# Turning the weighed sums: 32x32 blocks on VectorE in place of a ScalarE copy and TensorE transposes

## The chip, the cores and the metric

One core of a Trainium2 chip runs the whole kernel. The metric is the device time of one execution in microseconds, the median of three runs. Traces come from the hardware profiler.

## The reference, cut to what matters

64 sequences of 128 tokens (width 128) pass, each with its own context of 77 tokens, through a chain of layers: two light attention layers with one wide head each, then four attentions of 16 heads with head width 8, an 8-expert MoE between them, layer norms, and a feed-forward layer. The change touches the 16-head attentions only. Each computes, per sequence and head:

```
scores = q @ k.T / sqrt(8)                # 128 queries x 77 or 128 keys
attn   = softmax(scores)
out    = attn @ v                         # 128 queries x 8
out    = concat over heads -> [128, 128]
result = out @ out_w.T + out_b
```

## The kernel before, in words

**Tiling.** Sequences go in groups of four (GROUP), 16 groups. A pass of the main loop works on several groups at once, each at another stage, so that the layers of one group run beside the MoE of another; the first three passes and the last three are written out, 13 run in a loop. An attention m has 16 heads in four tiles of four heads (TILES, SLOTS); its unit of work is a couple, two heads for four sequences. Four attentions in the order CROSS2, CROSS3, SELF2, SELF3 (77, 77, 128, 128 keys; the last is causal and adds mask matmuls) give 32 units in a pass.

**One unit.** PE writes scores by query into two PSUM banks (L1293). DVE takes the negative maximum of each row into smax (L977). After a tile's two units PE turns smax (L1345) into bank Z, ACT copies it to m_sb (L758), and a DMA puts it beside q. Five units later PE writes the scores by key with the maximum folded in (L1315, its matmuls zipped with those of the current unit's scores by query), and ACT takes their exponential into probs (L763). One unit later "weigh" (L1363): PE multiplies probs with the values. Its result is written so that the 32 partitions of sequence b hold one head's 8 weighed sums and, in the ninth, the softmax's denominator; a tile's four heads fill the 512 columns of bank O.

**What happens to O.** After a tile's second unit ACT copies O to o_sb (phase "copy", L768). Two units later (OUT_LAG) comes the phase "back": PE turns o_sb by four 128x128 transposes into bank Z (L1376), and DVE takes the reciprocals of the denominators (L984) and multiplies (L986) into o_norm, with tokens on the partitions and (sequence, feature) on the free axis. When all four tiles are there, the phase "norm" turns o_norm by PE (L1132), ACT adds the value bias into feat (L733), and "sum" projects it (L1392).

**Who waits for whom.** A score group needs both banks by query and both by key free: smax and probs of the unit before. The next tile's first weigh needs O free, which is the semaphore o_sb. Z is shared by L1345 and L1376: L1345 waits until DVE has read the last turned tile (o_norm).

**Order.** Each engine has its own order of phases, a string of letters (TURNS) that mixes the heavy stream (MoE experts, attention units), the light stream (norms, projections, residuals), the layers and the inputs. Every heavy phase has a place in every engine's string, also where that engine has nothing to do in it. So "copy" has a place in DVE's order before any work is in it. Around the end of a pass that order is, for DVE:

```
... weigh2_1 copy2_0 back0_3 n32_turn ffn_in ffn_out n33_norm n33_hat result norm0 sum0 caq_norm
ctx_exp ctx_elu max2_3 turned2_3 weigh2_2 turned2_4 weigh2_3 copy2_1 back2_0 caq_hat turned2_5
weigh2_4 turned2_6 weigh2_5 copy2_2 back2_1 turned2_7 weigh2_6 weigh2_7 copy2_3 back2_2 ...
```

(kind, attention, unit or tile). For PE it is `weigh2_3 copy2_1 back2_0 turned2_5 weigh2_4 turned2_6 weigh2_5 copy2_2 back2_1 turned2_7 weigh2_6 caq_turn weigh2_7 copy2_3 back2_2 proj1 query1 back2_3 value1`.

Of the kernel before, what the change touches and what calls it, by code (L numbers as in the profile page):

```python
# [58 lines left out]
OUT_LAG = 2  # L59

# [99 lines left out]
def alone(stream):  # L160
    for _ in stream:
# [11 lines left out]
           o_sb=TILES, o_t=TILES, o_rden=TILES, o_norm=TILES, proj=3, proj_sb=3, low=2, dup=2,  # L173
# [19 lines left out]
def build(nc, a, out, steps):  # L193
    with ExitStack() as ctx:
# [127 lines left out]
        class Attention:  # L322
            def __init__(self, m):
                keys = TILES * GROUP * KEYS[m]
                self.k_wide = sb(f"k_int{m}", [P, keys + T - KEYS[m]], F16)
                self.k_int = self.k_wide[:, 0:keys].rearrange("p (j k) -> p j k", j=TILES)
                self.q_int = sb(f"q_int{m}", [P, TILES, N], F16)
                self.v_wide = sb(f"values{m}", [P, GROUP, HEADS * VC + VW - VC])
                self.v = self.v_wide[:, :, 0:HEADS * VC].rearrange("p b (h d) -> p b h d", h=HEADS)
                self.o_norm = sb(f"o_norm{m}", [P, GROUP, D])  # L330
# [15 lines left out]
        o_rden = [sb(f"o_rden{i}", [P, SLOTS, GROUP]) for i in range(2)]  # L346
# [92 lines left out]
        def rows_of(i):  # L439
            return slice(VW * i, VW * i + VW)  # L440
# [211 lines left out]
        def _(act):  # L652
# [76 lines left out]
            def together(r, m):  # L729
                g = r.sums[m]  # L730
                yield f"norm{m}"
                act.wait_ge(S["on_t"], at(g, "on_t"))
                act.activation(feat[:], X[0][:], ACT.Identity, bias=col(f"bv{m}")).then_inc(S["on_sb"], 1)  # L733

            def heavy(r):
# [15 lines left out]
                for phase, kind, m, h in heads_of(PASS):  # L751
# [8 lines left out]
                    elif kind == "turned":  # L760
                        yield phase
                        act.wait_ge(S["scores_t"], at(g, "scores_t", h + 1))
                        act.activation(probs[h % 2][0:nk], by_key[0:nk], ACT.Exp, scale=DH ** -0.5)\  # L763
                            .then_inc(S["probs"], 1)
                    elif kind == "copy":
                        yield phase
                        act.wait_ge(S["pv"], at(g, "pv", 2 * (h + 1)))
                        act.activation(o_sb[h % 2][:], O[:], ACT.Copy).then_inc(S["o_sb"], 1)  # L768
# [58 lines left out]
        def _(dve):  # L827
# [124 lines left out]
            def heavy(r):  # L952
# [15 lines left out]
                for phase, kind, m, h in heads_of(PASS):  # L968
# [3 lines left out]
                    if kind == "score":  # L972
# [5 lines left out]
                            .then_inc(S["smax"], 1)  # L978
                    elif kind == "back":
                        yield phase  # L980
                        j, x = h, att[m]
                        o_t = Z[:].rearrange("q (i b r) -> q i b r", i=SLOTS, r=VW)
                        dve.wait_ge(S["o_t"], at(g, "o_t", j + 1))
                        dve.reciprocal(o_rden[j % 2][:], o_t[:, :, :, DH]).then_inc(S["o_rden"], 1)  # L984
                        dve.wait_ge(S["o_rden"], at(g, "o_rden", j + 1))
                        dve.tensor_tensor(x.o_norm[:, :, rows_of(j)].rearrange("q b (i d) -> q i b d", d=DH),  # L986
                                          o_t[:, :, :, 0:DH],
                                          o_rden[j % 2][:].unsqueeze(3).broadcast_to([P, SLOTS, GROUP, DH]),
# [140 lines left out]
        def _(pe):  # L1129
# [5 lines left out]
            def layers(r):  # L1135
                g = r.n
                yield "ctx_turn"
                if not g.first:
                    pe.wait_ge(S["o_sb"], at(r.heads[None], "o_sb"))
                    pe.wait_ge(S["o_norm"], at(r.heads[None], "o_norm"))  # L1140
# [94 lines left out]
            def heavy(r):  # L1235

                a_free, b_free, o_free, z_free = [None, None], [None, None], None, None
                if r.f or r.t:
# [3 lines left out]
                    o_free, z_free = ("o_sb", p, TILES), ("o_norm", p, TILES)  # L1242
# [80 lines left out]
                for phase, kind, m, h in heads_of(PASS):  # L1323
# [45 lines left out]
                    elif kind == "back":  # L1369
                        yield phase  # L1370
                        pe.wait_ge(S["o_sb"], at(g, "o_sb", h + 1))
                        if z_free:
                            sem, p, count = z_free
                            pe.wait_ge(S[sem], at(p, sem, count))
                        for i in range(SLOTS):
                            last = pe.transpose(Z[:, i * T:(i + 1) * T], o_sb[h % 2][:, i * T:(i + 1) * T], ident[:])  # L1376
                        last.then_inc(S["o_t"], 1)
                        z_free = ("o_norm", g, h + 1)
# [202 lines left out]
```

## Time and profile before

| | |
|---|---|
| median of 3 runs | 2893.44 us (2888.07 to 2897.74) |
| the profiled execution | 2895.61 us, its span 2893.7 us |
| PE, DVE, ACT, POOL busy | 85%, 54%, 55%, 19% of the span |
| mean granted TensorE clock | 0.925 |
| DMA | 29 GB/s on the mean |

PE is TensorE's matmuls, PEld its weight loads, DVE VectorE, ACT ScalarE, POOL GpSimd, SP SyncE. A "PE MATMUL" duration is that of one pipelined matmul; a row of the timeline merges several and gives the time they take together. "[0.31 <-DVE o_norm L986]" says that the engine stood idle for 0.31 us and what released it. The granted clock is a share of 2.4 GHz; in a stretch it is 1.00 or 0.50 (1.2 GHz), or a mean of both. Times in the trace count from the start of the span.

### The profile page before, as it was taken

The numbers are of one execution on the slowest core, as the hardware profiler recorded it, in microseconds if no ns is written. First come the engines' busy times: TensorE is split into PE (matmuls) and PEld (weight loads), VectorE is DVE, ScalarE is ACT, GpSimd is POOL, SyncE is SP. The second block draws the span as 40 slices with busy tenths as digits, with TensorE's granted clock in tenths as the row PEclk, the third lists the DMA queues.
The fourth block names the chain that finished last, engine by engine and source line by source line (L and its number), as shares of the span: only waits on it lengthen the run. The fifth ranks groups of instructions, "written<-read, shape, count | busy, mean of one in ns | idle before, by whom it ended". The sixth has DMA issues, their size and how long they took to land. (4 is left out here: it accounts for less than half of the span.)

```text
span 2893.7 us, 72843 instructions
## 1 busy us (share of the span) xinstructions
PE 2450.4 (85%) x28224; PEld 1706.0 (59%) x28224; DVE 1572.3 (54%) x4577; ACT 1590.1 (55%) x2443; POOL 558.9 (19%) x726
## 2 busy tenths in 40 slices
PE   3647889898989889898989989898988989898975
PEld 2434656575756656575656657575665657564643
DVE  3253546656474656656474655647375665635232
ACT  1325555656666665656665655656556565644442
POOL 3111112221222222221122222121122222121111
PEclk9568889999999999999999999998999999997976
DMA  2100011101010111111020110101011110110000
GB/s 110 33 16 19 16 34 28 33 19 32 23 43 23 28 35 32 28 23 32 23 43 23 28 33 23 32 21 41 23 30 36 28 33 19 32 28 17 17 20 16
DMA packets 103791, 84.85 MB, mean 29 GB/s; under 512 B 15000, under 2 KB 102681, under 8 KB 102937
## 3 DMA queue, kind: packets, MB, share of 16 engines
q1 hardware_dynamic: 103449, 79.91, 11.8%
q8 instruction: 261, 4.28, 0.6%
q14 instruction: 81, 0.66, 0.1%
HBM read 14.21 MB, written 4.19 MB: 6 GB/s over the span
## 5 line engine op out<-in xcount | busy, mean ns | idle before, releaser
L977 DVE TENSOR_REDUCE smax<-by_query_banks 128x8 f32<-128x616 f32 (+1 forms) x512 | 516.1, 1008 | 304.9 <-PE by_query_banks L1293 302.5
L763 ACT ACTIVATE probs<-by_key_banks 77x1024 f32<-77x1024 f32 (+1 forms) x512 | 518.7, 1013 | 216.1 <-PE by_key_banks L1315 213.9
L1230 PEld LDWEIGHTS by_key_banks<-moe_w,hid 128*128 128x128 f32 x4096 | 478.2, 192 | 21.0 <-issue 7.2
L1230 PE MATMUL by_key_banks<-moe_w,hid 128*128 128x128 f32 x4096 | 483.4, 275 | 0.0
L745 ACT ACTIVATE hid<-by_query_banks,cols 128x512 f32<-128x512 f32 x512 | 337.5, 687 | 260.4 <-PE by_query_banks L1221 258.9
L1363 PE MATMUL weighed_bank<-probs,values 128*32 128x128 f32 x8192 | 356.3, 296 | 3.1 <-ACT probs L763 2.2
L1293 PE MATMUL by_query_banks<-k_int,q_int 32*128 32x128 f16 (+1 forms) x4096 | 197.4, 219 | 143.4 <-DVE smax L977 100.8
L1293 PEld LDWEIGHTS by_query_banks<-k_int,q_int 32*128 32x128 f16 x4096 | 117.6, 98 | 311.8 <-issue 203.5
L1363 PEld LDWEIGHTS weighed_bank<-probs,values 128*32 128x32 f32 x8192 | 206.8, 115 | 92.6 <-issue 40.7
L1219 PE MATMUL by_query_banks<-moe_hi,moe_w_hi 128*128 128x512 f16 x512 | 199.6, 390 | 60.9 <-issue 45.1
L1315 PE MATMUL by_key_banks<-q_int,k_int 32*128 32x128 f16 x4096 | 218.1, 229 | 6.3 <-ACT probs L763 6.0
L529 POOL TENSOR_TENSOR light_var_eps<-light_mean_var,ln_eps 128x4 f32<-128x4 f32 x96 | 26.9, 280 | 994.8 <-DVE light_mean_var L834 994.8
L758 ACT ACTIVATE m_sb<-turned_bank 16x128 f16<-16x128 f32 x256 | 68.0, 266 | 263.6 <-PE turned_bank L1345 262.0
L1220 PE MATMUL by_query_banks<-moe_lo,moe_w_hi 128*128 128x512 f16 x512 | 199.4, 389 | 0.0
L1221 PE MATMUL by_query_banks<-moe_hi,moe_w_lo 128*128 128x512 f16 x512 | 199.1, 389 | 0.0
L1376 PE MATMUL turned_bank<-ident,o_sb 128*128 128x128 f32 x1024 | 172.5, 293 | 8.0 <-DVE o_norm L986 8.0
L965 DVE SCALAR_TENSOR_TENSOR x_s<-by_key_banks,gates,x_s 128x128 f32<-128x128 f32 x512 | 143.5, 342 | 48.2 <-PE by_key_banks L1230 46.6
L768 ACT ACTIVATE o_sb<-weighed_bank 128x512 f32<-128x512 f32 x256 | 151.1, 590 | 8.1 <-PE weighed_bank L1363 7.8
L655 ACT ACTIVATE feat<-light_bank,cols 128x512 f32<-128x512 f32 x80 | 62.2, 777 | 168.7 <-PE light_bank L1132 166.8
L1315 PEld LDWEIGHTS by_key_banks<-q_int,k_int 32*128 32x128 f16 x4096 | 124.0, 97 | 50.8 <-issue 43.9
L1376 PEld LDWEIGHTS turned_bank<-ident,o_sb 128*128 128x128 f32 x1024 | 113.8, 145 | 64.2 <-issue 59.3
L529 POOL TENSOR_TENSOR layers_var_eps<-layers_mean_var,ln_eps 128x4 f32<-128x4 f32 x32 | 6.5, 202 | 719.2 <-DVE layers_mean_var L834 719.2
(232 smaller groups left out, 3897.9 us busy)
## 6 DMA issues: line engine op xcount, KB each, us to landing
q_int<-q_nat SPq DMA_DIRECT2D x256, 128.0 KB, 2.7
k_int<-k_nat SPq DMA_DIRECT2D x128, 128.0 KB, 2.7
k_int<-k_nat SPq DMA_DIRECT2D x128, 77.0 KB, 2.3
x_tok<-in_x SPq DMA_DIRECT2D x17, 256.0 KB, 3.0
q_int<-m_sb SPq DMA_DIRECT2D x256, 4.0 KB
out<-res SPq DMA_DIRECT2D x16, 256.0 KB, 2.3
ctx_tok<-in_ctx SPq DMA_DIRECT2D x17, 154.0 KB
hid<-in_moe_w SPq DMA_DIRECT2D x1, 2048.0 KB
```

The costliest lines, as they stand in the source:

```text
L745: act.activation(hidden[e % 2][:, c, :], A[c % 2], ACT.Gelu, bias=col(f"moe_b1_{e}_{c}")).then_inc(S["gelu"], 1)
L763: act.activation(probs[h % 2][0:nk], by_key[0:nk], ACT.Exp, scale=DH ** -0.5)\
L768: act.activation(o_sb[h % 2][:], O[:], ACT.Copy).then_inc(S["o_sb"], 1)
L977: dve.tensor_reduce(smax[h // 2 % 2][:, pair, :], scores, AX.X, ALU.max, negate=True)\
L1219: pe.matmul(A[c % 2], moe_w1[0][:, e, c, :], moe_hi[:], start=True, stop=False)
L1220: pe.matmul(A[c % 2], moe_w1[0][:, e, c, :], moe_lo[:], start=False, stop=False)
L1221: pe.matmul(A[c % 2], moe_w1[1][:, e, c, :], moe_hi[:], start=False, stop=True)\
L1230: last = pe.matmul(B[e % 2][:, seq_tok(b)], hidden[e % 2][:, c, seq_tok(b)], moe_w2[:, e, c, :], start=(c == 0), stop=(c == CHUNKS - 1))
L1293: done = pe.matmul(A[k][:, seq_keys(b, nk)], x.q_int[rows_of(i), j, seq_tok(b)], x.k_int[rows_of(i), j, seq_keys(b, nk)], start=not CAUSAL ...
L1315: done = pe.matmul(B[k][:, seq_tok(b)], x.k_wide[rows_of(i), at_keys:at_keys + T], x.q_int[rows_of(i), j, seq_tok(b)], start=not CAUSAL[m] ...
L1363: last = pe.matmul(O[VW * b:VW * b + VW, i * T:(i + 1) * T], x.v_wide[:, b, at_head:at_head + VW], probs[h % 2][:, k, seq_tok(b)], start=T ...
L1376: last = pe.transpose(Z[:, i * T:(i + 1) * T], o_sb[h % 2][:, i * T:(i + 1) * T], ident[:])
```

## The change

VectorE's transpose turns 32x32 blocks where they lie: block (partitions 32b.., columns 32c..) is turned within itself. O has, for sequence b, 32 rows of one head's results and 128 tokens per head. Turned by blocks straight from the bank, o_sb has partition 32b + t for token t of each quarter q of a sequence's tokens, and columns (head, quarter, result). "Back" then reads o_sb itself; PE has no part in it. o_norm gets quarters of tokens where it had sequences, and the copy of its turned form to feat puts the blocks back in order. The phases keep their places in all orders; "copy" gets its work on DVE in place of ACT.

```diff
+QUARTERS = 4
 PER = dict(...
-           o_sb=TILES, o_t=TILES, o_rden=TILES, o_norm=TILES, ...
+           o_sb=TILES, o_rden=TILES, o_norm=TILES, ...
-                self.o_norm = sb(f"o_norm{m}", [P, GROUP, D])
+                self.o_norm = sb(f"o_norm{m}", [P, QUARTERS, D])
-        o_rden = [sb(f"o_rden{i}", [P, SLOTS, GROUP]) for i in range(2)]
+        o_rden = [sb(f"o_rden{i}", [P, SLOTS, QUARTERS]) for i in range(2)]
 # ACT, together
-                act.activation(feat[:], X[0][:], ACT.Identity, bias=col(f"bv{m}")).then_inc(S["on_sb"], 1)
+                act.activation(feat[:].rearrange("f (b q t) -> f q b t", b=GROUP, q=QUARTERS),
+                               X[0][:].rearrange("f (q b t) -> f q b t", b=GROUP, q=QUARTERS), ACT.Identity,
+                               bias=col(f"bv{m}")).then_inc(S["on_sb"], 1)
 # ACT, heavy
-                    elif kind == "copy":
-                        yield phase
-                        act.wait_ge(S["pv"], at(g, "pv", 2 * (h + 1)))
-                        act.activation(o_sb[h % 2][:], O[:], ACT.Copy).then_inc(S["o_sb"], 1)
 # DVE, heavy
+                    elif kind == "copy":
+                        yield phase
+                        if not (g.first and h < 2):
+                            dve.wait_ge(S["o_norm"], at(g, "o_norm", h - 1))
+                        dve.wait_ge(S["pv"], at(g, "pv", 2 * (h + 1)))
+                        dve.transpose(o_sb[h % 2][:], O[:]).then_inc(S["o_sb"], 1)
                     elif kind == "back":
-                        o_t = Z[:].rearrange("q (i b r) -> q i b r", i=SLOTS, r=VW)
-                        dve.wait_ge(S["o_t"], at(g, "o_t", j + 1))
+                        o_t = o_sb[j % 2][:].rearrange("p (i q r) -> p i q r", i=SLOTS, r=VW)
+                        dve.wait_ge(S["o_sb"], at(g, "o_sb", j + 1))
 # PE, layers and heavy: what frees Z
-                    pe.wait_ge(S["o_norm"], at(r.heads[None], "o_norm"))
+                    pe.wait_ge(S["m_sb"], at(r.heads[None], "m_sb"))
-                    o_free, z_free = ("o_sb", p, TILES), ("o_norm", p, TILES)
+                    o_free, z_free = ("o_sb", p, TILES), ("m_sb", p, TILES)
 # PE, heavy
-                    elif kind == "back":
-                        yield phase
-                        pe.wait_ge(S["o_sb"], at(g, "o_sb", h + 1))
-                        if z_free:
-                            sem, p, count = z_free
-                            pe.wait_ge(S[sem], at(p, sem, count))
-                        for i in range(SLOTS):
-                            last = pe.transpose(Z[:, i * T:(i + 1) * T], o_sb[h % 2][:, i * T:(i + 1) * T], ident[:])
-                        last.then_inc(S["o_t"], 1)
-                        z_free = ("o_norm", g, h + 1)
```

## Rows read from the trace of the kernel before

**Rows 1.** The page, part 1: busy us, share of the span, instructions of each engine.
```profile
PE 2450.4 (85%) x28224; PEld 1706.0 (59%) x28224; DVE 1572.3 (54%) x4577; ACT 1590.1 (55%) x2443; POOL 558.9 (19%) x726
```

**Rows 2.** Groups by shape: busy us, mean ns of one, idle before and its releaser.
```profile
L977 DVE TENSOR_REDUCE smax<-by_query_banks 128x8 f32<-128x1024 f32 x256 | 312.2, 1219 | 141.9 <-PE by_query_banks L1293 140.1
...
L977 DVE TENSOR_REDUCE smax<-by_query_banks 128x8 f32<-128x616 f32 x256 | 204.0, 797 | 163.0 <-PE by_query_banks L1293 162.4
...
L1376 PE MATMUL turned_bank<-ident,o_sb 128*128 128x128 f32 x1024 | 172.5, 293 | 8.0 <-DVE o_norm L986 8.0
L768 ACT ACTIVATE o_sb<-weighed_bank 128x512 f32<-128x512 f32 x256 | 151.1, 590 | 8.1 <-PE weighed_bank L1363 7.8
...
L899 DVE COPY p<-turned_bank 128x512 f32<-128x512 f32 x16 | 11.1, 692 | 18.3 <-PE turned_bank L1132 18.3
```

**Rows 3.** Stretches of one pass: length; PE, PEld, DVE, ACT, POOL busy (count); clock; DMA.
```profile
1475.40:1499.40 24.00, 21.03 (x438) 13.46 (x438) 15.11 (x26) 19.23 (x30) 2.50 (x3) 1.00 0.19 41
1499.40:1524.20 24.80, 20.39 (x395) 12.09 (x390) 22.16 (x69) 15.42 (x24) 2.43 (x4) 1.00 0.22 46
1524.20:1532.80 8.60, 8.60 (x94) 4.19 (x97) 3.42 (x6) 6.10 (x9) 2.55 (x2) 1.00 0.01 2
1532.80:1556.40 23.60, 19.53 (x261) 13.86 (x261) 12.16 (x40) 12.72 (x17) 10.20 (x11) 1.00 0.11 26
```

**Rows 4.** In order of time, first stretch: start, us, engine, line, what, [idle before].
```profile
1487.21 0.21 PE L1293 MATMUL by_query_banks<-k_int,q_int 32*128 32x77 f16 x2
...
1487.55 0.64 PE L1363 MATMUL weighed_bank<-probs,values 128*32 128x128 f32 x16
1487.62 0.80 DVE L977 TENSOR_REDUCE smax<-by_query_banks 128x8 f32<-128x616 f32 x1 [0.70 <-PE by_query_banks L1293]
1487.66 1.02 ACT L763 ACTIVATE probs<-by_key_banks 77x1024 f32<-77x1024 f32 x1 [0.61 <-PE by_key_banks L1315]
1488.12 0.66 PE L1376 MATMUL turned_bank<-ident,o_sb 128*128 128x128 f32 x4
...
1488.83 0.21 PE L1293 MATMUL by_query_banks<-k_int,q_int 32*128 32x77 f16 x2
...
1489.55 0.27 PE L1345 MATMUL turned_bank<-ident,smax 128*16 128x128 f32 x1 [0.31 <-DVE o_norm L986]
...
1491.32 0.21 PE L1293 MATMUL by_query_banks<-k_int,q_int 32*128 32x77 f16 x2
```

**Rows 5.** In order of time, second stretch, DVE's instructions.
```profile
1499.90 1.23 DVE L977 TENSOR_REDUCE smax<-by_query_banks 128x8 f32<-128x1024 f32 x1 [0.21 <-PE by_query_banks L1293]
...
1501.07 0.26 DVE L984 RECIPROCAL o_rden<-turned_bank 128x16 f32<-128x16 f32 x1
1501.36 0.29 DVE L986 TENSOR_TENSOR o_norm<-turned_bank,o_rden 128x128 f32<-128x128 f32 x1
1501.62 1.23 DVE L977 TENSOR_REDUCE smax<-by_query_banks 128x8 f32<-128x1024 f32 x1
1502.77 0.86 DVE L830 BATCH_NORM_STATS2 light_stats<-x_moe 128x6 f32<-128x128 f32 x4
...
1504.07 1.19 DVE L977 TENSOR_REDUCE smax<-by_query_banks 128x8 f32<-128x1024 f32 x1
...
1508.50 1.23 DVE L977 TENSOR_REDUCE smax<-by_query_banks 128x8 f32<-128x1024 f32 x1 [0.49 <-PE by_query_banks L1293]
```

**Rows 6.** In order of time, the tail of the pass and the loop's turn.
```profile
1543.62 0.64 PE L1363 MATMUL weighed_bank<-probs,values 128*32 128x128 f32 x16
...
1544.67 1.29 DVE L861 SCALAR_TENSOR_TENSOR ctx_phi<-ctx_phi,ctx_tok 77x512 f32<-77x512 f32 x1
...
1545.89 0.24 DVE L984 RECIPROCAL o_rden<-turned_bank 128x16 f32<-128x16 f32 x1
...
1556.37 0.44 PE L1219 MATMUL by_query_banks<-moe_hi,moe_w_hi 128*128 128x512 f16 x1 [3.23 <-issue]
```

**Rows 7.** A stretch right after the loop's turn, columns as in Rows 3.
```profile
1556.60:1560.00 3.40, 3.40 (x16) 2.10 (x15) 0.00 (x0) 1.37 (x2) 0.00 (x0) 0.50 0.69 146
```

More of the change, by code:

```diff
@@ L172 @@
 PER = dict(scores=COUPLES, smax=COUPLES, m_t=TILES, m_sb=TILES, scores_t=COUPLES, probs=COUPLES, pv=COUPLES,
-           o_sb=TILES, o_t=TILES, o_rden=TILES, o_norm=TILES, proj=3, proj_sb=3, low=2, dup=2,
+           o_sb=TILES, o_rden=TILES, o_norm=TILES, proj=3, proj_sb=3, low=2, dup=2,
            on_t=1, on_sb=1, attn=1, attn_sum=1, ln=9, rs=2, turn=1, feat=1)
@@ L981, in heavy @@
                         j, x = h, att[m]
-                        o_t = Z[:].rearrange("q (i b r) -> q i b r", i=SLOTS, r=VW)
-                        dve.wait_ge(S["o_t"], at(g, "o_t", j + 1))
+                        o_t = o_sb[j % 2][:].rearrange("p (i q r) -> p i q r", i=SLOTS, r=VW)
+                        dve.wait_ge(S["o_sb"], at(g, "o_sb", j + 1))
                         dve.reciprocal(o_rden[j % 2][:], o_t[:, :, :, DH]).then_inc(S["o_rden"], 1)
                         dve.wait_ge(S["o_rden"], at(g, "o_rden", j + 1))
-                        dve.tensor_tensor(x.o_norm[:, :, rows_of(j)].rearrange("q b (i d) -> q i b d", d=DH),
+                        dve.tensor_tensor(x.o_norm[:, :, rows_of(j)].rearrange("p q (i d) -> p i q d", d=DH),
                                           o_t[:, :, :, 0:DH],
-                                          o_rden[j % 2][:].unsqueeze(3).broadcast_to([P, SLOTS, GROUP, DH]),
+                                          o_rden[j % 2][:].unsqueeze(3).broadcast_to([P, SLOTS, QUARTERS, DH]),
                                           ALU.mult).then_inc(S["o_norm"], 1)
```

## The prediction

> **What bounds the kernel now.** I read the page's busy shares first, then the groups of instructions, then the busy times by stretch of one pass of the loop, then the instructions in order of time. The shares name TensorE, busy 85%, with VectorE at 54% and ScalarE at 55% [rows 1]. Taken alone they say: take work from TensorE, give it to VectorE, gain. The stretches say something else [rows 3]. They cover the attention half of one pass. In the first (reduces over 77 keys, mostly) PE is busy 21.03 of 24.00 us and DVE 15.11. In the second (reduces over 128 keys, with layer norms and gate arithmetic on DVE) DVE is busy 22.16 of 24.80 us and PE 20.39. There the reader should see that DVE goes from one instruction to the next, and that what idles it is the hand-over smax, scores, smax, as in the 0.49 us ahead of the reduce at 1508.50 [rows 5]. Third, PE runs without a gap (8.60 of 8.60). Fourth, the tail, PE has 19.53 of 23.60, and 3.23 us of the rest is the loop's turn [rows 6]. So PE sets the time of stretches one, three and four, DVE that of two. The MoE half of a pass has no instruction of this change.
>
> I call units of two heads 0 to 31 and follow "pairs", from the scores of an odd unit to those of the next odd one. Each pair has one copy and one turning back; there are 16 of either in a pass.
>
> **What the change removes.** On PE 1024 transposes, busy 172.5 us, 4 to a pair at 0.67 us; on ACT 256 copies of 590 ns [rows 2]. It adds 256 DVE transposes of 128x512 from PSUM. It moves the wait for the output bank O: PE's next even "weigh" waited for ACT's copy, and waits for DVE's. It removes one wait: the max transpose (L1345) no longer waits for o_norm to free Z. The reciprocal and the multiplication stay, with as many elements, out of SBUF; I cost that at 0 (an estimate of 0.05 us either way for each, some 0.5 us a pass where DVE binds). ACT's output with its order of blocks I cost at 0 too: same 512 elements.
>
> **The price of one DVE transpose (T).** No row shows one. The nearest row is DVE's copy of 128x512 from PSUM, 692 ns [rows 2]. A following instruction starts about 0.08 us before its forerunner's end (1501.62 + 1.23 against 1502.77, [rows 5]), so it takes 0.61 us of the queue. From below: 0.51, ACT's 590 ns for the same copy less the 0.08. From above: an operation that takes two cycles an element. The two reduces, 616 and 1024 elements in 797 and 1219 ns, differ by 1.03 ns an element [rows 2], so 512 elements more are 0.53 us, and T is 1.14. I take 0.61, by the nearest row.
> The Trainium skill (VectorE: DVE Perf Modes, the section on the TRN2 errata) gives 120 + elements cycles at 0.96 GHz for an operation out of PSUM; for 512 elements that is an estimate of 658 ns. The copy's row says 692, the sum goes by the row, and with the page's figure it would be some 0.2 us a pass smaller.
>
> **First stretch, 1475.4 to 1499.4.** Take the pair from 1487.21 [rows 4]. Now: scores at 0; weigh at 0.34; four transposes at 0.91 to 1.57; next scores at 1.62; L1345 at 2.34, held 0.31 us by o_norm; from there 1.77 us to the next pair. Sum 4.11. After: PE is free at 0.91, but the next scores write both pairs of banks and the exponential of 1.02 us that began at 0.45 ends at 1.47; with 0.06 for the semaphore (an estimate) they start at 1.53. L1345 follows the group by 0.34, at 1.87. Plus 1.77: 3.64. So 0.66 us of PE work gives 0.47. DVE has room: reduce 0.41 to 1.13 (the next may start then), T to 1.74, reciprocal and product to 2.24 (0.29 and 0.21 from start to start, [rows 5]), reduce to 3.04. T waits for the weigh, which ends at about 1.0, before the reduce does; behind T stand the reciprocal, the product and the next reduce. Over the six pairs: 0 (no turning back yet in the first), 0.45, 0.17 (the exponential is late there behind a projection's copy, so only the L1345 part), 0.47, 0.44 (then ACT's max copy and two exponentials bind), 0.2 (reduces over 128 keys: scores 0.44, reduce 1.14, T 0.61, reciprocal and product 0.50, reduce 1.23, semaphore 0.06 bind at 3.98, against 4.20 now). Together -1.7 us.
>
> **Second stretch, five pairs to 1524.2.** DVE's queue in the first [rows 5]: reduce 1499.90, reciprocal 1501.07, product 1501.36, reduce 1501.62, statistics 1502.77, reduce 1504.07. T goes in between the first reduce and the reciprocal, in front of everything. The weighed sums are ready before that reduce ends, so T waits for nothing and is simply added: the second reduce moves from 1501.62 to about 1502.17, and the statistics and the next reduce with it. Four pairs give 0.55 to 0.61; the one with the router gives 0.40, since PE was as late as DVE there. Together +2.8. PE's 0.66 us a pair buys nothing here: its scores wait for smax.
> **Third stretch.** DVE waits for PE, so T is hidden; PE's scores wait for a reduce that ends 0.12 us before the transposes did: -0.1.
>
> **Fourth stretch, the tail.** Here the kept order decides. In DVE's order the copy of the last attention's second tile stands behind the final layer norm, the residual, its statistics and the 1.29 us ctx_phi at 1544.67, where ACT copies as soon as the weighed sums are there. PE's weigh, at 1543.62, needs O free. DVE comes out of ctx_phi to a reciprocal at 1545.89 [rows 6], and T would start there; less 0.5 us, as the tail's first transposes are gone, T runs from 1545.4 to 1546.0 and the weigh starts at 1546.1. PE is ready for it at about 1542.5 (1543.6 less two groups of transposes): a stall of some 3.5 us. Behind it are queued mask, scores and weigh of three more units, each bound to an exponential of 1.02 us. Chaining those (weigh 0.57, mask 0.45, scores 0.33, exponential 1.02, next weigh, then the projection's 2.9 us) I get PE's last instruction 1.1 us later than now, though the tail's five groups of transposes are gone.
> The clock: after the loop's turn, PE idle 3.23 us, comes a stretch at a granted 0.50, 1.2 GHz, of 3.4 us [rows 7]. A stall of 3.5 us in the tail is likely to bring another. At half speed 3.4 us lose up to 1.7; most of the chain behind it is ACT's, so I take +0.6, between 0 and 1.7.
>
> **Sum.** -1.7 + 2.8 - 0.1 + 1.1 + 0.6 = +2.7 us a pass. The loop makes 13 passes: +35 us. The six passes outside it hold three attention sets with PE waiting often and at a low clock; 0, between -8 and +8. The profiled execution took 2895.61 us with a span of 2893.7; 2895.6 + 35 = 2931. It lies 2.2 us above the median of 2893.44, so the forecast is 2929 us, 1.2% slower. With T at 0.51 it is 2921. A measurement of this kernel can tell about 0.3% (9 us) from no change.
>
> **Rivals.**
> *PE binds everywhere (2800 us).* For: 85% busy. If DVE's 46% idle took the transposes, each of 16 pairs gave 0.45 us: 7.2 a pass, 94 in all. Against: DVE's 22.16 of 24.80 us in the second stretch. It decides from the point where T is shorter than the idle time DVE has inside a pair; there it is under 0.5 us and lies in the hand-over, which T can't use. With only stretches one and three as worked out and the rest neutral it is 2870 (-1.8 by 13).
> *Gains and losses cancel (2893).* T nearer 0.45 and no loss in the tail.
> *The tail's stall is hidden (2906).* The 3.5 us were then waited for anyway; stretch two stays: +1.0 a pass.
> *T takes twice as long (2984).* It then also binds two pairs of the first stretch, so eight places by 0.53 are 4.2 us a pass, 55 more. For and against: no row shows DVE turning anything; that its other operations out of PSUM take one cycle an element speaks a little against it.
> The Trainium skill (Vector Engine (DVE) Microarchitecture Reference, 3.8) says the reorder array is "Pipelined to sustain one element per cycle per lane". No run here shows it yet; by it T is the plain copy's time, and this rival falls.
> *The clock falls in the second stretch as well (2949).* PE's share there drops from 82% to about (20.39 - 5 x 0.5) / 27.6 = 65%. At 1.2 GHz weigh and scores last longer; most hides behind DVE, so up to 1.5 us a pass, 20 in all.
>
> **Chances.** Forecast 0.40, stall hidden 0.14, T double 0.13, clock 0.12, cancel 0.07, faster in whole or half 0.14. Slower 0.79, same 0.07, faster 0.14. The range of 8 in 10 leaves out the faster cases and the upper half of T double: 2888 to 2984.
>
> **What would show it.** Right: in the stretch like [rows 3]'s second, DVE near 25 of 27.5 us; a DVE transpose near 0.69 us with its follower 0.61 after its start; pairs of the first stretch at 3.65 instead of 4.11; L1345 no longer after o_norm; a weigh near the end of each pass that waits about 3 us for DVE's o_sb, and a second stretch at 0.50 there. Wrong: T over 0.9 us; PE not waiting in the tail; a pass of the loop that gets shorter.

## The result, and the profile after

The changed kernel took 3003.28 us (median of 4 runs, 2996.54 to 3008.28), the kernel before 2892.85 beside it (2888.07 to 2897.74): ratio 1.038, 95% interval 1.0352 to 1.0408. It is 110 us slower. The prediction said slower, 2929 us, with a range that ended at 2984.

First the busy shares of the page, as in [rows 1].

```profile
PE 2440.4 (81%) x27200; PEld 1650.3 (55%) x27200; DVE 1734.4 (58%) x4833; ACT 1463.6 (49%) x2187; POOL 556.9 (19%) x726
```

PE has 1024 matmuls less and only 10 us less busy time: the transposes' 172.5 us are gone, and most of that comes back because more matmuls ran at the lower clock. Of the run before 436 us were granted 0.50, and PE was busy in 325 of them; of this one 804 and 633. At half speed half of the 308 us more is a price: 154 us (an estimate), near the 162 that came back. Next the groups by shape (busy us, mean ns of one, idle before and releaser), which answer to [rows 2]:

```profile
L1368 PE MATMUL weighed_bank<-probs,values 128*32 128x128 f32 x8192 | 402.7, 326 | 43.6 <-DVE o_sb L983 41.6 <-ACT probs L766 1.6
L976 DVE TENSOR_REDUCE smax<-by_query_banks 128x8 f32<-128x1024 f32 x256 | 312.2, 1220 | 160.9 <-PE by_query_banks L1298 157.1 <-issue 2.1
L983 DVE STREAM_TRANSPOSE o_sb<-weighed_bank 128x512 f32<-128x512 f32 x256 | 181.6, 709 | 121.0 <-PE weighed_bank L1368 121.0
...
L991 DVE TENSOR_TENSOR o_norm<-o_sb,o_rden 128x128 f32<-128x128 f32 x256 | 90.0, 351 | 8.9
...
L898 DVE COPY p<-turned_bank 128x512 f32<-128x512 f32 x16 | 11.1, 691 | 18.3 <-PE turned_bank L1137 18.3
```

The turning takes 709 ns, 18 more than a plain copy of the same shape (L898). The weigh (L1368) now waits 41.6 us for DVE's o_sb. The stretches that answer to [rows 3], in the same columns:

```profile
1530.90:1553.80 22.90, 18.98 (x422) 12.03 (x426) 17.90 (x32) 16.19 (x24) 2.49 (x3) 0.93 0.19 44
1553.80:1584.30 30.50, 22.59 (x367) 12.75 (x371) 25.41 (x74) 12.97 (x19) 2.43 (x4) 0.78 0.17 37
1584.30:1592.80 8.50, 8.35 (x90) 3.71 (x93) 4.41 (x7) 5.72 (x8) 2.54 (x2) 1.00 0.01 2
1592.80:1620.00 27.20, 20.99 (x240) 13.20 (x239) 15.45 (x44) 10.77 (x13) 9.82 (x11) 0.81 0.08 19
```

The first stretch is 1.1 us shorter. The second is 5.7 longer at a mean granted clock of 0.78, where the kernel before had 1.00; the tail 3.6 longer at 0.81. Within the second, DVE's instructions in order of time (start, us), beside [rows 5]:

```profile
1554.42 1.23 DVE L976 TENSOR_REDUCE smax<-by_query_banks 128x8 f32<-128x1024 f32 x1
1555.56 0.71 DVE L983 STREAM_TRANSPOSE o_sb<-weighed_bank 128x512 f32<-128x512 f32 x1
1556.19 0.21 DVE L989 RECIPROCAL o_rden<-o_sb 128x16 f32<-128x16 f32 x1
1556.44 0.29 DVE L991 TENSOR_TENSOR o_norm<-o_sb,o_rden 128x128 f32<-128x128 f32 x1
1556.65 1.22 DVE L976 TENSOR_REDUCE smax<-by_query_banks 128x8 f32<-128x1024 f32 x1
1557.78 0.86 DVE L829 BATCH_NORM_STATS2 light_stats<-x_moe 128x6 f32<-128x128 f32 x4
```

From one reduce to the next 2.23 us, where it was 1.72: the turning stands between them, and its follower starts 0.63 us after it. And in the tail, beside [rows 6]:

```profile
1604.26 1.28 DVE L860 SCALAR_TENSOR_TENSOR ctx_phi<-ctx_phi,ctx_tok 77x512 f32<-77x512 f32 x1
...
1605.46 0.70 DVE L983 STREAM_TRANSPOSE o_sb<-weighed_bank 128x512 f32<-128x512 f32 x1
...
1606.22 1.08 PE L1368 MATMUL weighed_bank<-probs,values 128*32 128x128 f32 x16 [2.94 <-DVE o_sb L983]
...
1607.23 1.03 PE L1313 MATMUL by_key_banks<-mask_k,ident_bf 128*128 128x512 bf16 x2
```

The weigh waits 2.94 us behind ctx_phi and then takes 1.08 us, not 0.64: it runs at the lower clock.

Means over 11 of the loop's 13 passes (the second to the twelfth), worked out from the starts of the units' scores. "0-5" is the time from the scores of unit 0 to those of unit 5, and so on; "tail" runs from unit 31 to the first matmul of the MoE stage, "MoE.." from there to the next pass; "low" is the time in units 19 to 29 at a granted clock of 0.50. This table is the measure in all that follows. (The levels that some expectations give for the pairs, such as 26.1 us in e2's, are not the table's for units 19 to 29; there only the forecast change can be compared.)

```
us per pass       0-5    5-19   19-29  (low)   29-31   tail   MoE..  pass
before            8.94   29.42  24.71   0.0    8.59    23.39  69.30  164.35
after             9.43   27.79  30.31  12.8    9.04    27.16  69.41  173.15
e1_order          9.69   27.85  30.35  12.6    9.11    24.72  70.29  171.99
e2_fill           9.40   27.21  29.27   6.1    9.30    27.36  69.69  172.22
e6_fill8          9.78   27.77  27.92   0.0    9.03    24.58  69.18  168.26
e7_order2         9.50   27.23  29.63  11.3    9.43    22.78  69.77  168.33
e14_after_even   10.95   28.68  28.96   8.1    8.82    27.28  69.07  173.77
e12_after_small  10.58   28.94  28.89   6.2    8.72   26.52  68.90  172.55
e3_pe_only        8.66   27.02  26.59   7.9    8.52    23.19  69.66  163.63
e5_pe_only_fill   9.16   27.30  24.33   0.0    8.59    23.19  69.71  162.28
e4_dve_copy       8.95   30.16  27.85   3.2    8.81    27.81  68.04  171.62
e8_cross2         9.52   27.66  27.02   3.1    8.59    23.34  69.03  165.17
e9_cross2_pad65   9.70   28.15  24.70   0.0    8.59    23.45  72.92  167.51
e11_cross2_small 10.38   27.27  24.71   0.0    8.59    23.31  72.99  167.25
e13_cross2_even   9.83   27.44  24.71   0.0    8.59    23.37  69.01  162.95
e10_before_pad63  9.47   28.68  27.79   3.7    8.59    23.30  70.19  168.01
```

8.80 us a pass by 13 passes is 114 us, the whole of the 112.5 by which the span grew: the passes outside the loop lost nothing.

### The profile page after: what moved, and what is told of

The parts are those of the page before. It is cut to its first block and busy times, and to the rows that moved or that the text cites. A ratio compares the mean times of both kernels' runs of the same rounds, so it can differ in the third digit from the quotient of the medians.

```text
span 3006.2 us, 70805 instructions
## 1 busy us (share of the span) xinstructions
PE 2440.4 (81%) x27200; PEld 1650.3 (55%) x27200; DVE 1734.4 (58%) x4833; ACT 1463.6 (49%) x2187; POOL 556.9 (19%) x726
## 5 line engine op out<-in xcount | busy, mean ns | idle before, releaser
L1368 PE MATMUL weighed_bank<-probs,values 128*32 128x128 f32 x8192 | 402.7, 326 | 43.6 <-DVE o_sb L983 41.6
L1298 PE MATMUL by_query_banks<-k_int,q_int 32*128 32x128 f16 (+1 forms) x4096 | 213.5, 232 | 201.2 <-DVE smax L976 143.7
L1298 PEld LDWEIGHTS by_query_banks<-k_int,q_int 32*128 32x128 f16 x4096 | 126.8, 104 | 398.2 <-issue 231.0
L1368 PEld LDWEIGHTS weighed_bank<-probs,values 128*32 128x32 f32 x8192 | 230.5, 126 | 151.2 <-issue 59.9
L983 DVE STREAM_TRANSPOSE o_sb<-weighed_bank 128x512 f32<-128x512 f32 x256 | 181.6, 709 | 121.0 <-PE weighed_bank L1368 121.0
L1320 PE MATMUL by_key_banks<-q_int,k_int 32*128 32x128 f16 x4096 | 241.1, 247 | 6.1 <-ACT probs L766 4.4
L530 POOL TENSOR_TENSOR light_var_eps<-light_mean_var,ln_eps 128x4 f32<-128x4 f32 x96 | 26.1, 272 | 1053.3 <-DVE light_mean_var L833 1053.3
L1320 PEld LDWEIGHTS by_key_banks<-q_int,k_int 32*128 32x128 f16 x4096 | 137.1, 105 | 64.3 <-issue 50.8
L1292 PE MATMUL by_query_banks<-mask_q,ident_bf 128*128 128x512 bf16 x256 | 98.7, 476 | 67.9 <-DVE smax L976 67.9
L1224 PEld LDWEIGHTS by_query_banks<-moe_hi,moe_w_hi 128*128 128x128 f16 x512 | 50.4, 98 | 113.8 <-issue 49.1
```

The lines of the kernel that those rows point to most:

```text
L983: dve.transpose(o_sb[h % 2][:], O[:]).then_inc(S["o_sb"], 1)
L1224: pe.matmul(A[c % 2], moe_w1[0][:, e, c, :], moe_hi[:], start=True, stop=False)
L1298: done = pe.matmul(A[k][:, seq_keys(b, nk)], x.q_int[rows_of(i), j, seq_tok(b)], x.k_int[rows_of(i), j, seq_keys(b, nk)], start=not CAUSAL ...
L1320: done = pe.matmul(B[k][:, seq_tok(b)], x.k_wide[rows_of(i), at_keys:at_keys + T], x.q_int[rows_of(i), j, seq_tok(b)], start=not CAUSAL[m] ...
L1368: last = pe.matmul(O[VW * b:VW * b + VW, i * T:(i + 1) * T], x.v_wide[:, b, at_head:at_head + VW], probs[h % 2][:, k, seq_tok(b)], start=T ...
```

## Experiments

**The tail's stall: e1_order and e7_order2.** e1 is the changed kernel with one copy earlier in DVE's order; e7 moves the next one too.

```
  DVE: ... max2_3  copy2_1  sum0 caq_norm ctx_norm x_norm ctx_hat ... caq_hat ...   # e1: copy2_1 was behind ctx_phi's phase
  DVE: ... copy2_2  caq_hat ...                                                     # e7: e1, and copy2_2 was behind caq_hat
```

> The changed kernel with one move in DVE's order: the copy of the last attention's second tile (copy2_1) stands ahead of the residual sum0, before the final statistics and ctx_phi. Theory A (the stall in the tail and the clock spell behind it cost 3.7 us a pass, and removing the stall removes both): the tail from the scores of unit 31 to the first MoE matmul falls from 27.1 us to 21.5 to 23 us, under the 23.4 us of the kernel before, and the time from 3003 to 2930 to 2950 us. Rival B (the wait was there anyway, the tail is held by DVE's norms and ACT's exponentials): the tail stays within 1 us of 27.1, the time within 15 us of 3003.

> e1_order with the copy of the last attention's third tile (copy2_2) ahead of the hats caq_hat as well. In e1_order a weigh in the tail still waited 1.20 us for that copy, and the tail took 24.7 us against 23.4 before. Theory A (what is left over in the tail is again a copy behind layer-norm work): the tail falls to 23.2 to 23.9 us, the time by 8 to 15 us to 2970 to 2977. Rival B (it is the clock or the exponentials): the tail stays at 24.7, the time at 2985.

e1 took 2985.11 us (1.031 of before, 1.0261 to 1.0359), e7 2946.45 (1.0214, 1.0154 to 1.0274). The tail went from 27.16 to 24.72 and to 22.78 us. In e1 the wait had only moved to the next copy, which stands behind caq_hat's normalization (L839; tail of e1, in order of time):

```profile
1766.54 1.11 DVE L839 TENSOR_SCALAR hat<-x_ca,light_mean_var,light_rstd 128x128 f32<-128x128 f32 x4 [0.82 <-POOL light_rstd L533]
1767.57 0.71 DVE L983 STREAM_TRANSPOSE o_sb<-weighed_bank 128x512 f32<-128x512 f32 x1
...
1768.33 0.65 PE L1368 MATMUL weighed_bank<-probs,values 128*32 128x128 f32 x16 [1.20 <-DVE o_sb L983]
```

So the kept order cost 4.4 us a pass, stall and clock together, about half of the loss; with both copies moved the tail is 0.6 us shorter than before the change. Neither forecast was hit in size: e1 gained 18 us where 53 to 73 were expected, since its tail stayed at 24.72, and e7 gained 39 over e1 where 8 to 15 were. Of e7's 3.7 us a pass the tail gave 1.9; 0.7 came in units 19 to 29 and 0.6 in units 5 to 19, which the moved copy does not explain, and e7's four times spread over 32 us.

**Does the clock follow PE's missing work: e2_fill, e6_fill8.** Transposes of the identity, used by nobody, stand where PE's transposes were: e2 is the changed kernel with four in each of six phases; e6 is e1 with eight in each, and four behind five of the weighs.

```
+ elif kind == "back":
+     yield phase
+     if (m, h) in FILLED:                    # (CROSS3, 1..3), (SELF2, 0..2)
+         if z_free: pe.wait_ge(...)          # as the transposes waited
+         for i in range(SLOTS):              # e6: range(8)
+             pe.transpose(Z[:, i * T:(i + 1) * T], ident[:], ident[:])
```

> The changed kernel with four transposes of the identity added on PE in six of the 16 turning-back phases (the units 19 to 29, where PE waits for smax); they compute nothing that is used. Theory A (in the second stretch half of the loss is PE at 1.2 GHz, because it has 0.66 us less to do in each pair): more work on PE makes it faster: the five pairs of units 19 to 29 fall from 26.1 us by 1.5 to 2.8 us, the granted clock there goes from 0.82 to near 1.00, the time falls by 20 to 36 us. Rival B (only DVE's queue, longer by 0.63 us a pair and by late hand-overs, makes the loss; the clock is a bystander): no change in the pairs or 0 to 0.3 us longer each, time 3003 to 3020 us.

> e1_order (the changed kernel with copy2_1 ahead of sum0) with more filling on PE in the second stretch: eight transposes of the identity in the turning-back phases of units 19 to 29 and four behind five even weighs there. They compute nothing that is used. It asks what DVE's queue alone costs when the clock stays up. Theory A: the granted clock in the second stretch is near 1.00, its five pairs take 28 us (25.1 before plus 3.1, as with the DVE copy in e4_dve_copy) against 30.1 in e1_order, and the time is 20 to 30 us under e1_order's 2985: 2955 to 2965. Rival B (DVE's queue alone makes the 5 us): pairs at 30 us or more, time 2985 or above.

e2: 2984.46 us (1.0265, 1.0212 to 1.0319); e6: 2941.75 (1.0171, 1.0131 to 1.021). Useless PE work made the kernel faster, by 19 us (20 to 36 expected) and, over e1, by 43 (20 to 30 expected). With the clock at 1.00 throughout units 19 to 29, e6 needs 27.92 us there, 3.2 over the kernel before, and the changed kernel's further 2.4 us are the clock. The split is good to some 0.2 us: e6's added work costs time of its own where PE binds (unit 24 to 25 takes 3.42 us for 2.94). In e2, whose filler is smaller, two of the 11 passes kept the clock at 1.00 there: both took 27.71 us, 3.0 over the kernel before. Their pairs cost +0.39, +1.21, -0.14, +0.96 and +0.56 us. So DVE's queue costs 3.0 to 3.2 us a pass and the clock 2.4 to 2.6.

The clock's part sits in single places. In the changed kernel unit 24 to 25 takes 2.94 us in the three passes in which the clock is up there, and 5.29 in the eight in which it is not; units 27 to 29 take 6.20 us at full clock and 7.05 where some 2.3 us of them are at 0.50. The pair of units 21 to 23 takes 5.86 us at either clock: there DVE hides PE's.

**PE's side alone: e3_pe_only, e5_pe_only_fill.** ACT copies as before, PE's transposes are left out, DVE has no turning and a multiplication in place of the reciprocals; e5 adds e2's filler. Both leave out the turning and the denominators, so what they compute is not the attention; they serve to time it.

```
- dve.transpose(o_sb[h % 2][:], O[:])
+ act.activation(o_sb[h % 2][:], O[:], ACT.Copy)
- dve.reciprocal(o_rden..., o_t[:, :, :, DH])
+ dve.tensor_scalar(o_rden..., o_t[:, :, :, DH], 0.0, 0.02, ALU.mult, ALU.add)
```

> PE's part of the change alone: no transposes on PE, the copy of O is ACT's as before, DVE has no transpose; DVE multiplies by a constant in place of the reciprocals, and what it reads is not turned, so the attention's values are left wrong. Theory A (the loss comes from what was put into DVE's queue and the clock that follows from its waits): the first stretch gains 1.8 us, the second 0 to 1 us, the tail 2 us a pass: 2835 to 2870 us. Rival B (taking work off PE lowers its clock by itself): spells at 1.2 GHz in the second stretch and 2880 to 2920 us.

> e3_pe_only (no transposes on PE, none on DVE; the attention's values are left wrong) with four transposes of the identity put back on PE in the six turning-back phases of units 19 to 29, as in e2_fill. In e3_pe_only the pair of units 23 to 25 took 7.22 us on the mean against 5.33 before, with 5.7 us of it at a granted 0.50. Theory A (taking 0.66 us of work a pair off PE by itself drops the clock there): the pair comes back to 5.3 to 5.6 us, no spell at 0.50 in the second stretch, the time 15 to 28 us under e3_pe_only's 2874.6. Rival B (the spell comes from something else, as the other order of waits for bank Z): the pair stays near 7.2 us and the time at 2875 or above.

e3: 2874.55 us (0.9915, 0.9882 to 0.9948); e5, which does more on PE, 2857.15 (0.9899, 0.9865 to 0.9934). With the price on DVE gone, taking all 1024 transposes from PE is worth 0.85%, and 1.0% where part of them is put back as filler. e3 came out between its two theories: the first stretch gained (2.4 us in units 5 to 19), and the spells at 1.2 GHz that rival B named were there too, 7.9 us a pass. e5 removed them, 2.3 us a pass in units 19 to 29, with no turning on DVE anywhere; its time fell by 17 us, as forecast. The same pair, units 23 to 25, in e3 and then in e5, in the columns of [rows 3]:

```profile
1496.40:1504.60 8.20, 7.89 (x86) 4.59 (x88) 4.85 (x20) 4.02 (x6) 0.00 (x0) 0.50 0.51 114
```

```profile
1485.90:1491.10 5.20, 5.04 (x89) 3.18 (x93) 4.44 (x18) 3.55 (x6) 0.00 (x0) 1.00 0.81 178
```

The same instructions but for e5's four added transposes, 8.20 us at 1.2 GHz and 5.20 at 2.4. PE is busy in 7.89 and 5.04 us of it: it binds either way, for the router's matmuls stand in it. The tail is 23.19 us in both, 23.39 before: there PE's transposes were worth 0.2 us.

**DVE's side alone: e4_dve_copy.** The kernel before, transposes kept on PE, with ACT's copy of O made by DVE (`dve.tensor_copy`).

> DVE's part alone: the kernel before, with its copy of O (128x512, not turned) done by DVE in place of ACT, in the same place of DVE's order; PE keeps its transposes. Theory A (DVE's queue and the tail's stall): five pairs 0.6 us longer each, so +2.8 us, the first stretch unchanged within 0.5 us, the tail 3 to 4 us longer, and the clock in the second stretch near 1.00 since PE keeps its work: 2965 to 2985 us. Rival B (the loss is the same without a clock spell): 3003 us or more.

2987.69 us (1.0304, 1.0267 to 1.034), units 19 to 29 at 27.85, tail 27.81; 2965 to 2985 was expected. A plain copy in the same place loses 7.3 of the change's 8.8 us a pass: the loss comes of 0.6 us in DVE's queue and of a weigh that waits for it, not of the turning. The parts differ: units 5 to 19 lose 0.7 us, as PE keeps its transposes, and unit 24 to 25 is at full clock in every pass (3.1 to 3.2 us). The clock is not up everywhere, though PE has its old work: 3.2 us at 0.50 in units 19 to 29, 6.2 in the tail. So waits for DVE lower it too, and not the missing work alone. One of its 11 tails had no time at 0.50: 25.46 us, where the ten with 6.8 us of it took 27.8 to 28.2.

**The change where DVE has room: e8_cross2.** Only CROSS2's units (1 to 8) are turned by DVE.

```
+ TURNED = (CROSS2,)
+ elif kind == "copy" and m in TURNED:  dve.transpose(o_sb[h % 2][:], O[:])   # else ACT copies
+ elif kind == "back" and m in TURNED:  pe.sem_inc(S["o_t"], 1)               # else PE transposes
```

> The kernel before with the change in the first attention (CROSS2) only: its four tiles are turned by DVE, whose copies and turnings back fall into the first stretch (units 7 to 15), where DVE has room; the other three attentions keep ACT's copy and PE's transposes. Theory A (the change pays where PE binds and costs where DVE binds): the pairs of units 9 to 17 are 0.3 to 0.5 us shorter each, the second stretch and the tail as before with no spell at 0.50, 1.3 to 1.7 us a pass less: 17 to 22 us under the kernel before, 2872 to 2880 us, faster than both. Rival B (what is gained there is lost to later waits): within 8 us of the kernel before.

2905.24 us (1.0057, 1.0027 to 1.0087), a miss: slower by 0.6% where a gain of as much was expected. Units 5 to 19 gave their 1.8 us, the first five lost 0.6, and units 23 to 25, of which nothing was changed, took 7.39 us for 5.33. What SyncE's queue and PE did there:

```profile
1673.94 0.60 SPq L466 DMA_DIRECT2D k_int<-k_nat  x1
1674.58 1.80 SPq L467 DMA_DIRECT2D q_int<-q_nat  x1
1676.41 0.60 SPq L466 DMA_DIRECT2D k_int<-k_nat  x1
1677.06 0.61 SPq L467 DMA_DIRECT2D q_int<-q_nat  x1
...
1677.48 0.60 PE L1313 MATMUL by_query_banks<-mask_q,ident_bf 128*128 128x512 bf16 x2 [1.77 <-DMA q_int<-q_nat]
```

One issue of SELF3's transfers takes 1.80 us where the others take 0.60, and the mask waits 1.77. The DMA's view of 1674.5 to 1676.5 has one packet of another queue in it; the same stretch of the kernel before (1508.4 to 1510.4) has none:

```profile
q1 hardware_dynamic: 275, 0.25, 58.4%
q8 instruction: 1, 0.02, 4.5%
```

It is a block of 16 KB of a program. Of the 512 such issues in the kernel before 31 took over 0.7 us, and all of them overlap such a packet or follow its end by less than 0.3 us (38 of 38 in e8). A packet is not enough: 88 issues of the usual 0.6 us stand as near to one (78 in e8). From pass to pass most blocks come within a few instructions of the same places of PE's program, 16 or 17 in its 3732 instructions; so I take them for PE's. e8's program is 33 instructions shorter in a pass and 97 ahead of the loop, and the block that came 4.4 us ahead of unit 24 came mostly 2.9 to 3.7 ahead of it, where SELF3's transfers are being issued.

**Moving the blocks alone: e9_cross2_pad65, e10_before_pad63.** e8, and the kernel before, with small transposes ahead of everything, where PE idles.

```
  pe.wait_ge(s_fill, filled)
+ for _ in range(65):            # e10: 63
+     pe.transpose(Z[0:VW, 0:VW], ident[0:VW, 0:VW], ident[0:VW, 0:VW])
```

> The kernel with the change in CROSS2 alone (2905 us, 0.6% slower than the kernel before although its first stretch, units 5 to 19, was 1.75 us per pass shorter), with 65 small transposes of the identity put on PE ahead of everything, where PE idles until 18 us. They change nothing in the loop but where PE's instructions stand in their blocks of 16 KB: 130 instructions later, as many as CROSS2's missing transposes had moved them (99 ahead of the loop and 33 in each pass). Theory: the loss at units 23 to 25 came of a fetch of PE's instructions (16 KB, about 1 us) that moved from 4.4 us ahead of unit 24, before SELF3's transfers, to 3.0 to 3.5 us ahead of it, among them, where one transfer's issue took up to 2.0 us in place of 0.6 and the mask matmul waited for it. Then unit 23 to 24 is back at 2.4 us in every pass, the clock stays up, 24 to 25 is 2.94 us in every pass, and the whole is 2893 - 13 x 1.75 = about 2870 us, faster than before. Rival: CROSS2's missing PE work itself lowers the clock and the fetch only stood near it; then 24 to 25 is 5.3 us in some five of 11 passes again and the whole stays at 2895 to 2905.

> The kernel before, whole, with 63 small transposes of the identity on PE ahead of everything (126 instructions, which put the blocks of 16 KB where the kernel with the change in CROSS2 alone has them in SELF3's units). No work in the loop changes. Theory of the fetch: the fetch falls among SELF3's transfers, unit 23 to 24 goes from 2.4 to 3 to 4 us, 24 to 25 becomes 5.3 us in some passes, and the whole is slower by 13 x 1.5 to 2.5 = 20 to 32 us, 2913 to 2925. Rival, that where instructions stand is of no account: 2893, all stretches as before.

e10: 2938.58 us (1.0128, 1.008 to 1.0175), with a loop in which nothing is changed; 2913 to 2925 was expected, so the effect is real and was taken too small. The group of the mask's matmuls, kernel before and then e10:

```profile
L1287 PE MATMUL by_query_banks<-mask_q,ident_bf 128*128 128x512 bf16 x256 | 82.7, 407 | 39.8 <-DVE smax L977 36.1 <-DMA q_int<-q_nat 3.7
```

```profile
L1287 PE MATMUL by_query_banks<-mask_q,ident_bf 128*128 128x512 bf16 x256 | 83.6, 411 | 59.1 <-DVE smax L977 36.9 <-DMA q_int<-q_nat 22.2
```

The wait for the transfer grows from 3.7 to 22.2 us; in six of the 11 passes the clock falls behind it and unit 24 to 25 takes over 5 us. e9: 2927.87 us (1.0093, 1.0064 to 1.0122), a miss in the whole: SELF3's units are back at 5.31 us in every pass, but the MoE stage, ahead in the loop, takes 3.6 to 3.9 us more with 7.5 us at 0.50 in place of 2.9. A pad ahead of the loop moves all blocks, and mends one place at the cost of another. The trace shows what is hit in the MoE stage (e9, PE in order of time):

```profile
1579.84 0.63 PE L1245 MATMUL by_query_banks<-moe_hi,moe_w_hi 128*128 128x512 f16 x1
1582.02 0.61 PE L1246 MATMUL by_query_banks<-moe_lo,moe_w_hi 128*128 128x512 f16 x1 [1.54 <-issue]
```

In all 11 passes this matmul, some 3.4 us into the stage, stands behind 1.5 to 2.6 us of idle PE that nothing in the profile explains, 1.2 to 1.5 us after a block of 16 KB has landed; the kernel before has no such gap. It looks as if PE waited for its own program there, which no run isolates.

**Length kept: e11_cross2_small, e13_cross2_even.** e8 with small matmuls in place of the missing transposes.

```
  pe.transpose(Z[0:SLOTS * GROUP, 0:T], smax..., ident[:]).then_inc(S["m_t"], 1)
+ for _ in range(SLOTS if m in TURNED else 0):      # e13: range(2 if m in TURNED else 0)
+     pe.matmul(Z[VW:2 * VW, 0:VW], ident[:, 0:VW], ident[:, 0:VW], start=True, stop=True)
```

> The kernel with the change in CROSS2 alone, and behind each of CROSS2's four transposes of the maxima four small matmuls of the identity (32 columns, 32 rows out, into an unused part of the bank), in place of the four full transposes that are gone: PE's program is then as long as before everywhere, within one instruction in a pass, so its blocks of 16 KB are fetched where they were before, in the MoE stage too (there the pad of 65 ahead of the loop had cost 3.9 us per pass). Theory: the first stretch keeps its 1.75 us per pass, SELF3's units are as before (23 to 25 in 5.3 us), the MoE stage too (69.3 us), and the whole is 2893 - 13 x 1.75 = about 2870 us. Rival, that turning by DVE in CROSS2 costs something outside the first stretch whatever the fetches do: 2890 to 2905.

> The kernel with the change in CROSS2 alone, and two small matmuls of the identity behind each of CROSS2's transposes of the maxima. The trace of the run with four showed that each of them is four instructions (two passes of a weight load and a matmul), so PE's program had become 31 instructions longer in a pass than before, and its blocks came at the indices of the run with the pad of 65, with the same 3.7 us per pass more in the MoE stage. With two the program is one instruction shorter than before in a pass. Theory of the fetches: both the MoE stage (69.3 us) and SELF3's units (23 to 25 in 5.3 us) are as before, the first stretch keeps its 1.75 us, and the whole is about 2870 us, some 0.8% faster than before. Rival: turning by DVE in CROSS2 costs in the MoE stage or in the first units of the pass whatever the fetches do; 2890 to 2925.

e11: 2923.64 us (1.0106, 1.008 to 1.0132). I had taken a matmul for two instructions, and it is four; in the MoE stage its blocks come as far from the end of the pass as e9's, and the stage takes as long, 72.99. e13, with two: 2880.74 us (0.9955, 0.9932 to 0.9977), faster than the kernel before by 0.45% (less than hoped, but clear of no change) and than the changed one. Its mask group:

```profile
L1313 PE MATMUL by_query_banks<-mask_q,ident_bf 128*128 128x512 bf16 x256 | 82.2, 405 | 39.9 <-DVE smax L986 36.2 <-DMA q_int<-q_nat 3.7
```

First stretch, SELF3 and MoE are all as expected. That the small matmuls' work mended units 23 to 25 is excluded by e9, which adds none in the loop and has them at 5.31 too; that it mended the MoE stage, by e11, which adds twice as much and has it at 72.99. Of the expected 2870 it misses 11 us: the first five units of a pass took 0.9 us more than before, as they did in e8, e9 and e11 (0.6 to 1.4); why, no run shows.

**The same for the whole change: e12_after_small, e14_after_even.** The changed kernel with four or five such matmuls (e12), and with two or three (e14), behind each transpose of the maxima.

> The changed kernel, whole, with four or five such small matmuls behind each transpose of the maxima: PE's program is as long in a pass as before the change, within a few instructions, so its blocks are fetched where they were before. Theory: the 110 us that the change lost are DVE's queue, the clock and the tail, not where the fetches fall; it stays at 2985 to 3003 (the small matmuls are work of some 0.2 us for PE in each pair and may hold the clock up a little). Rival: the moved fetches are a large part of the loss; then 2960 or less, with stretches shorter that hold no DVE wait.

> The changed kernel, whole, with two or three such small matmuls behind each transpose of the maxima, which makes PE's program as long in a pass as before the change within one or two instructions (the run with four or five had made it 143 longer, since each is four instructions). Theory: DVE's queue, the clock and the tail hold the loss: pairs 19 to 29 stay at 28 to 30 us against 24.7, the tail at 25 to 27 against 23.4, and the whole at 2970 to 3005. Rival: the place of the fetches is a large part of the loss, 2950 or less.

e12: 3012.92 us (1.0422, 1.039 to 1.0454), with a program 143 instructions too long. e14: 3014.84 (1.041, 1.0359 to 1.0461), with a program as long in a pass as before, within two instructions. Both lie 10 us above the range that was expected: the added matmuls cost 2.4 us a pass in units 0 to 19 (e14). e14's blocks stand where they were from the MoE stage on; in the units up to 31 many stand 30 to 70 instructions off, so it is no full control for these. The changed kernel's own trace settles the place that e8 lost at, in the group of the mask's matmuls:

```profile
L1292 PE MATMUL by_query_banks<-mask_q,ident_bf 128*128 128x512 bf16 x256 | 98.7, 476 | 67.9 <-DVE smax L976 67.9
```

None of it waits for a transfer there, and its MoE stage takes 69.41 us for 69.30. So the moved blocks show no part in the change's 110 us; they are why e8 did not show its gain.

## Why the prediction was wrong, point by point

The direction and the mechanisms were foreseen: DVE's queue in the second stretch, the copy behind ctx_phi in the tail. The step that failed is the clock, in two terms of the sum. It stood at 0 in the second stretch and costs 2.4 to 2.6 us a pass; it stood at +0.6 in the tail and costs some 2.3 (an estimate, below).

- **T.** Predicted 0.61 us of the queue, measured 0.63; duration 709 ns, against 692 for the copy [rows 2]. The Trainium skill (Vector Engine (DVE) Microarchitecture Reference, 3.8), one element per cycle per lane, agrees with that; the rival of the double price fell.
- **First stretch.** Predicted -1.7, measured -1.80 for its units 7 to 19 in the mean of 11 passes, -1.63 for 5 to 19 (the pair of [rows 4] takes 3.63 us, predicted 3.64). Right.
- **Second stretch.** Predicted +2.8, measured +5.6. The queue's part is +3.0 to +3.2 (e2's two passes at full clock, e6). That it is so near to 2.8 is in part luck: at full clock the five pairs gave -0.14 to +1.21, where four were forecast at 0.55 to 0.61 and the router's at 0.40. The failed step is the clock, which I had at 0 in the sum and at 1.5 at most as a rival: it costs 2.4 to 2.6 us a pass. I had argued that weigh and scores at half speed hide behind DVE. They do in units 21 to 23 (5.86 us at either clock); the pair that holds the router's matmuls does not: unit 24 to 25 takes 2.94 us at full clock and 5.29 at half.
- **Third stretch.** Predicted -0.1, measured +0.45. In the three passes with no time at 0.50 in it, it is 0.1 us shorter, as predicted; in the other eight the low clock reaches into it and it takes up to 1.5 us more.
- **Tail.** Predicted +1.7, measured +3.8. The place was right (2.94 us waited, 3.5 predicted), the size not: I counted 1.1 for the stall and 0.6 for the clock. The time at 0.50 in the tail rose from 0.2 to 7.4 us a pass. The changed kernel's tails with 3.4 us of it took 26.1 us in the mean and those with 10.2 took 28.3, so that 7.2 us cost some 2.3 (an estimate), and the stall with all else some 1.5. e4 agrees: 2.5 us between a tail with none and those with 6.8. The mis-sized term is the clock again. The credit for five groups of transposes is small: e3, with its tail free of DVE's copies, is 0.2 us shorter than before.
- **The product.** "Costs 0" was wrong a little: 351 ns in the mean against 291, +15 us busy in all. See the last section.
- **The sum.** +2.7 a pass by 13 should have been +8.8: of the 6.1 missing, 2.8 is the second stretch (2.4 the clock and 0.4 the queue by e6), 2.1 the tail, 0.6 the third stretch, 0.7 the first units, the first stretch and the MoE stage.

The range failed because its upper end came from T, a duration, where the unknown with the larger price was the clock. As a rival that had a chance of 0.12 and a price of 20 us; in the second stretch alone it cost 31 to 34 (2.4 to 2.6 by 13).

## What to carry to other kernels

Work taken from PE in a stretch where PE is not the bound gains little there and can lower its clock (e3 against e5); the price then appears at the next PE-bound group, so look for that group first. Work moved from an engine that was idle at that point (ACT) to one with an in-order queue needs its place in that queue chosen anew. And before a change of a per cent is judged, see whether it moved where program blocks are fetched: keep the number of PE's instructions, or change it alone as a control.

## What the runs showed of the hardware that I had not expected

- **Program blocks collide with transfers.** Beside a 16 KB block of a program the issue of a transfer of 128 KB can take up to 2.1 us in place of 0.6. 126 instructions ahead of the loop made the unchanged kernel 1.3% slower (e10).
- **Useless PE work pays.** Filler raised PE's work and shortened the whole: 3003 to 2984 (e2), 2875 to 2857 (e5).
- **POOL holds a DVE product.** With both inputs now in SBUF the product ends only with POOL's addition beside it; before, one input lay in PSUM and it took 291 ns. From the loop's turn of the changed kernel:

```profile
1617.75 1.26 POOL L545 TENSOR_TENSOR skip<-x_hat,rows 128x512 f32<-128x512 f32 x1
1617.99 1.17 DVE L991 TENSOR_TENSOR o_norm<-o_sb,o_rden 128x128 f32<-128x128 f32 x1
```

21 of the 256 took 467 to 1174 ns so, and each of them ended 0.15 us after a POOL operation of 128x512 that had started before it. Small ones do not hold it: 15 products ran in their usual 0.29 us beside POOL's light_rstd (L533, 128x4), which had started some 0.66 us earlier. The Trainium skill (SBUF — State Buffer, "SBUF: two separate sides") calls the port pair of the two engines an exclusive lock, taken by a DVE operation with two inputs in SBUF against a GpSimd operation that reads SBUF; the 21 products agree, the 15 beside L533 do not show it, and I should have weighed it.
